# Four edits at both ends of an attention and convolution kernel on eight cores: operand depth, dummy products, last query group, column halves

## The chip, the cores and the metric

The kernel runs on the 8 cores of one Trainium2 chip, one launch. Every core works alone on its own inputs; nothing is exchanged. The time is the device time of the slowest core in microseconds (us). The engines are TensorE (PE in the rows; its weight loads are PEld), VectorE (DVE), ScalarE (ACT), GpSimd (POOL) and SyncE, whose queue issues every transfer (SPq).

## The reference

The input x is (4, 256, 64, 64). Layer 0 normalises groups of 8 channels and is an attention over the 4096 pixels of an image:

```python
x_avg = 3x3 mean of gn(x);  x_max = 3x3 maximum of gn(x)
cat = concatenate([x_avg, x_max])                 # 512 channels
feat_b, feat_c = wb @ cat + bb, wc @ cat + bc     # 32 channels each
feat_d = wd @ cat + bd                            # 256 channels
attn = softmax(feat_b^T feat_c)                   # 4096 x 4096
x = x + alpha * (feat_d attn^T) + (1 - alpha) * gn(x)
```

Layer 1 normalises again (gn), convolves every channel with a 3x3, a 5x5 and a 7x7 kernel of its own, and adds the three with softmax weights ("the gate"), which a small network finds from the mean over pixels of a pointwise product of all three: `weights = softmax(mish(g @ w_a1.T + b_a1) @ w_a2.T + b_a2)`. The output is x plus that weighted sum.

## The kernel before, in words

A core takes one image and half of its 256 channels (`OWN = 128`) as its own; it computes the attention output of all 256, since the gate needs their means, and convolves its own half. Numbers of full precision are split in a high and a low float16 part, and a product is three: high by high, high by low, low by high.

**Pools and projections (0 to about 130 us).** The pixels go through in 8 chunks of 512 (`NCH`, `CHUNK`). GpSimd makes the 3x3 sums, VectorE the 3x3 maxima (`pool_step`, L354 to L369); ScalarE normalises both (L895) and takes the high part (L904); VectorE subtracts for the low part (`low_pool`, L510). TensorE then makes, for chunk j, the queries and keys in one product of 12 terms with 64 output columns (`query_key_product`, L1048 to L1058, `qkps` on partitions 0 to 63), and the values in 48 products (`value_product`, L1072). Queries and keys are scaled by ScalarE (`query_key_high`, L912) with per-row scales that VectorE writes once (`product_scales`, L453, L455), split (L916 ScalarE, `query_key_low` L517 VectorE), and copied by six transfers a chunk (L1264) into `bq` and `ck`, where the three parts stand on 96 partitions. VectorE's own order is written out by hand: low value parts, a pool step, the next chunk's low pools, a pool step, the low query/key part, and so on. ScalarE and TensorE do likewise; all queues are in order.

**Attention (to about 545 us).** 32 query tiles of 128 by 4 key blocks of 1024 make 128 blocks. For block b: scores (L1099, 2 products), running maximum (L531, VectorE), exponentials twice (L930, L933, ScalarE), low part (L317, GpSimd), a transposing transfer (L1284, SyncE), 24 value products (L1115 to L1117) five blocks later (`LAG`), and collection (L553, L557, VectorE). Blocks 0, 1 and 2 start while the last chunks are still projected. SyncE issues the transposes after all query/key transfers. Four query tiles make a group of 512 pixels. When a group is done, TensorE turns it (`turn_sums`, 8 transposes, L1126), VectorE adds it to the residual (`x1_chunk`, L584), takes statistics (L589) and sums at the edges (`x1_edges`, L598), and SyncE stores it in DRAM (`store_x1`, L1274). The last group, chunk 6, is done after the last block.

**Gate chain (to about 562 us).** Every step waits for the one before, through a counter that `link` raises: aggregate the statistics (L739, counter value `me`), products for group means (L1173), variance, square root (ScalarE L997), means of the three convolutions from tap sums (L749 to L769, `mean_k`), hidden layer product (L1177), window scales (L1181), gate product (L1184), exponentials, the 7x7 kernel of each channel (L832 to L839, `uk`), output scales (L842 to L847, `spread_out`, product L1188). SyncE meanwhile stores the edge rows (L1290), which need the mean, and loads the windows (L1296); the kernels (L1300) after `uk`.

**Convolution.** 16 groups of 8 channels, by two: a pair. For group gi ScalarE normalises a window tile (L1008) and takes the high part (L1015), VectorE the low part (`window_low`, L807), and VectorE spreads the kernels to two banded matrices (`band`, L818, 7 taps each). TensorE makes 21 terms for each group of the pair, each group on one half of the output partitions and hence of the array's columns (L1205). ScalarE evacuates (L1022), SyncE stores (L1316, L1319). Window and band buffers are `DEPTH` = 4 groups deep: group gi waits for the convolution of pair gi // 2 - 2. Loads are `XWR` = 4 groups ahead.

`raise_clock` issues 8 products of 512 columns on constant data, whose result is not used: once before chunk 0 and once after `uk`.

Of the kernel before, what the change touches and what calls it, by code (L numbers as in the profile page):

```python
# [32 lines left out]
N = H * W  # L33
# [35 lines left out]
XWR = 4  # L69
DEPTH = 4  # L70
# [12 lines left out]
def build(nc, x, wall, w7, wpw, wa1, wa2, cols, rows, consts, spread, out):  # L83
    ctx = ExitStack()
    with ctx:
# [42 lines left out]
        qk_scale = sb("qk_scale", [64, 1])  # L128
        qk_bias = sb("qk_bias", [64, 1])
# [54 lines left out]
        def from_ring(size):  # L184
# [6 lines left out]
        xgh, xgl = (from_ring(DEPTH * NT * W // 2).bitcast(F16).rearrange("p (u t w) -> p u t w", u=DEPTH, w=W)  # L191
                    for _ in range(2))
# [8 lines left out]
        st1 = sb("st1", [P, CT, NCH, 6])  # L201
        ecol = sb("ecol", [P, CT, 6, NCH])
        esum = sb("esum", [P, CT, 6])
        emk = sb("emk", [P, CT, 3, 6])
        mk_first = sb("mk_first", [P, CT, 3])
        crow = sb("crow", [P, CT, 7, 3])
# [11 lines left out]
        tmat = flatp[:, VK:VK + DEPTH * SEG * MO // 2].bitcast(F16)\  # L218
# [86 lines left out]
        QK_ROWS = 16 * 6  # L305
# [94 lines left out]
        def _(dve):  # L400
# [42 lines left out]
            def product_scales(part):  # L443

                for i in range(part, part + 1):
# [6 lines left out]
                    q = slice(i * C8, (i + 1) * C8)  # L452
                    link(V.tensor_scalar(qk_scale[q], small[q, i:i + 1], small[q, 6 + i:7 + i],  # L453
                                         QK_TOP / (XS * WS), ALU.mult, ALU.mult))
                    link(V.tensor_scalar(qk_bias[q], col[q, BBC:BBC + 1], small[q, 6 + i:7 + i], QK_TOP,  # L455
                                         ALU.mult, ALU.mult))
# [136 lines left out]
            def x1_edges(g):  # L593

                T = V.tensor_tensor
                rows4 = x0[:, :, ts(ORDER[g], CHUNK)].rearrange("p t (r w) -> p t r w", w=W)
# [4 lines left out]
                if ORDER[g] not in (0, NCH - 1):  # L601
                    return
# [13 lines left out]
            def tap_sums():  # L616
# [6 lines left out]
                regions(V.tensor_reduce(wtaps[:], w7s[:], X, ALU.add))  # L623
                yield
# [769 lines left out]
```

## Time and profile before

| what | us |
|---|---|
| median of 3 runs (lowest, highest) | 615.14 (614.46, 615.22) |
| the profiled execution's own time | 614.91 |
| its span, slowest core (core 3) | 613.1 |
| spans of the eight cores | 609.4 to 613.1 |
| TensorE busy | 537.4 (88%) |
| VectorE busy | 472.7 (77%) |
| ScalarE busy | 423.3 (69%) |
| GpSimd busy | 354.0 (58%) |
| mean granted TensorE clock, die 0 and die 1 | 0.967, 0.969 |

The span runs from the first to the last instruction of the core; the time holds 1.8 us more around it. The granted clock is given as a share of 2.4 GHz: 1.00 is 2.4 GHz and 0.50 is 1.2 GHz. Busy shares are means over stages with different limits, so the table alone does not say what a stage waits for.

### The profile page before, as it was taken

How to read it: one execution, taken by the hardware profiler on the slowest of the kernel's cores; microseconds unless marked ns; L12 is line 12 of the kernel's file. 1: busy time of each engine (PE TensorE's matmuls, PEld its weight loads, DVE VectorE, ACT ScalarE, POOL GpSimd, SP SyncE). 2: the span in 40 equal slices, each digit the busy share in tenths (PEclk: the TensorE clock that was granted, in tenths of full speed). 3: DMA queues.
4: the chain of work that ended last, by engine and by line, in shares of the span. 5: the costliest groups of instructions: out<-in, count | busy, mean ns of one | idle time of the engine just before them, and what ended most of it. 6: DMA issues, size and time to landing. Idle time of an engine off the chain costs nothing.

```text
span 613.1 us, 11445 instructions; the slowest of 8 cores (609.4 to 613.1 us)
## 1 busy us (share of the span) xinstructions
PE 537.4 (88%) x4280; PEld 413.5 (67%) x4280; DVE 472.7 (77%) x893; ACT 423.3 (69%) x546; POOL 354.0 (58%) x189
## 2 busy tenths in 40 slices
PE   1176879969999999999999999999999999954996
PEld 0144556646888778778878878878878887842554
DVE  4989999566766997897797697688678769757554
ACT  4575788767777777678678777768768877505463
POOL 2999992136766667566666666657766766500000
PEclk9998999998999999999999999999999999985899
DMA  8400000059999999999999989989999998944342
GB/s 244 160 1 10 18 22 22 25 114 138 187 168 162 159 171 183 164 172 182 165 166 184 186 157 184 198 146 172 199 167 166 185 179 160 174 63 113 98 144 84
DMA packets 291848, 85.78 MB, mean 140 GB/s; under 512 B 284624, under 2 KB 286672, under 8 KB 291792
## 3 DMA queue, kind: packets, MB, share of 16 engines
q1 hardware_dynamic: 291792, 85.04, 74.2%
q8 instruction: 34, 0.56, 0.4%
q14 instruction: 22, 0.18, 0.1%
HBM read 9.86 MB, written 5.77 MB: 25 GB/s over the span
## 4 chain that ended last, share of the span: by engine, by line
PE 58%; DVE 22%; issue 7%; ACT 5%; POOL 4%; DMA 3%; SPq 1%; DVEq 0%; POOLq 0%; ACTq 0%
PE bank L1115 15%; PE bank L1117 14%; PE bank L1116 14%; PE score L1099 7%; POOL pbuf L317 4%; DVE state L531 3%; DVE cat L510 3%; PE score L1205 2%; PE bank L1205 2%; PE bank L1057 2%; PE bank L1126 1%; DVE pbuf L818 1%; ACT padded L933 1%; DVE ring L565 1%; DVE score L354 1%
## 5 line engine op out<-in xcount | busy, mean ns | idle before, releaser
L317 POOL TENSOR_TENSOR pbuf<-padded,pbuf 128x1024 f16<-128x1024 f32 x128 | 272.4, 2129 | 164.2 <-ACT padded L933 163.5
L1115 PE MATMUL bank<-vh,cat 128*128 128x257 f16 x1024 | 282.0, 275 | 1.7 <-DVE state L557 0.6
L1117 PE MATMUL bank<-vh,cat 128*128 128x257 f16 x1024 | 279.9, 273 | 0.0
L1116 PE MATMUL bank<-vl,cat 128*128 128x256 f16 x1024 | 278.3, 272 | 0.0
L930 ACT ACTIVATE pbuf<-score,state,escale 128x1024 f16<-128x1024 f32 x128 | 154.2, 1204 | 103.0 <-DVE state L541 86.9
L531 DVE TENSOR_REDUCE state<-score 128x1 f32<-128x1024 f32 x128 | 156.2, 1221 | 70.6 <-PE score L1099 70.2
L933 ACT ACTIVATE padded<-score,state,escale 128x1024 f32<-128x1024 f32 x128 | 153.2, 1197 | 0.0
L1115 PEld LDWEIGHTS bank<-vh,cat 128*128 128x128 f16 x1024 | 99.2, 97 | 34.9 <-issue 11.4
L1116 PEld LDWEIGHTS bank<-vl,cat 128*128 128x128 f16 x1024 | 101.1, 99 | 23.1 <-issue 0.3
L1117 PEld LDWEIGHTS bank<-vh,cat 128*128 128x128 f16 x1024 | 98.7, 96 | 15.4
L1099 PE MATMUL score<-ck,bq 96*128 96x512 f16 x256 | 76.7, 381 | 6.9 <-ACT padded L933 6.9
L557 DVE SCALAR_TENSOR_TENSOR state<-state,bank 128x257 f32<-128x257 f32 x96 | 45.6, 475 | 8.0 <-PE bank L1117 7.5
L1057 PE MATMUL bank<-cat,wqk 128*64 128x512 f16 x96 | 26.4, 432 | 17.3 <-DVE cat L510 17.3
L1099 PEld LDWEIGHTS score<-ck,bq 96*128 96x128 f16 x256 | 24.5, 98 | 12.4 <-ACT padded L933 8.3
L1057 PEld LDWEIGHTS bank<-cat,wqk 128*64 128x64 f16 x96 | 11.1, 123 | 31.1 <-DVE cat L510 14.6
L534 DVE TENSOR_SCALAR state<-state,nescale 128x1 f32<-128x1 f32 x128 | 27.4, 214 | 4.5
L895 ACT ACTIVATE ring<-ring,gbias,gscale 128x512 f32<-128x512 f32 x32 | 24.2, 804 | 5.8 <-DVE ring L369 5.2
L510 DVE TENSOR_TENSOR cat<-ring,cat 128x1024 f16<-128x1024 f32 x16 | 27.6, 1752 | 0.2 <-ACT cat L904 0.2
L936 ACT ACTIVATE state<-state 128x1 f32<-128x1 f32 x96 | 27.7, 289 | 0.0
L1072 PE MATMUL bank<-wh,cat 128*128 128x256 f16 x160 | 27.3, 273 | 0.0
L565 DVE TENSOR_SCALAR ring<-state,rden 128x256 f32<-128x256 f32 x32 | 24.5, 765 | 1.1
L1205 PE MATMUL bank<-ring,pbuf 112*64 112x504 f16 (+3 forms) x168 | 21.2, 419 | 3.4 <-DVE pbuf L818 3.4
(203 smaller groups left out, 571.4 us busy)
## 6 DMA issues: line engine op xcount, KB each, us to landing
x<-x SPq DMA_DIRECT2D x8, 512.0 KB, 11.5
ring<-x1w SPq DMA_DIRECT2D x16, 224.0 KB, 3.1
cat<-pbuf SPq DMA_TRANSPOSE x128, 4.6
x1w<-x SPq DMA_DIRECT2D x8, 256.0 KB, 2.9
out<-ring SPq DMA_DIRECT2D x8, 256.0 KB, 2.1
x1w<-x SPq DMA_DIRECT2D x14, 96.0 KB, 2.9
wpws<-wpw SPq DMA_DIRECT2D x1, 768.0 KB, 10.8
pbuf<-uker SPq DMA_DIRECT2D x16, 42.9 KB
```

Source lines behind the costliest of these rows:

```text
L317: eng.tensor_tensor(pair[:, KB:2 * KB], full[:, b % FULL, :], pair[:, 0:KB], ALU.subtract).then_inc(s_done, 1)
L510: V.tensor_tensor(catl[:, q % 2, ks, :], ring[:, kind, q % RING], cath[:, q % 2, ks, :], ALU.subtract).then_inc(s_lodve, 1)
L531: V.tensor_reduce(peak[:, b:b + 1], scored(b)[:], X, ALU.max).then_inc(s_peak, 1)
L557: V.scalar_tensor_tensor(sums, sums, corr[:, b:b + 1], acc[b % 2][:, 0:C + 1], ALU.mult, ALU.add).then_inc(s_col, 1)
L930: A(split[b % SPLIT][:, 0:KB], scored(b)[:], ACT.Exp, bias=beta[:, b:b + 1], scale=escale[:])
L933: A(full[:, b % FULL, :], scored(b)[:], ACT.Exp, bias=beta[:, b:b + 1], scale=escale[:])\
L1057: ins = MM(qkps[j % 2][0:64, :], w, m, start=(i == 0), stop=(i == len(terms) - 1))
L1099: ins = MM(scored(b)[:, ts(i, CHUNK)], bq[0:96, ts(query_tile(b), P)], ck[0:96, ts(2 * kb + i, CHUNK)], start=True, stop=True)
L1115: MM(to[:, 0:C + 1], hi, vh[:, t, 0:C + 1], start=(j == 0), stop=False)
L1116: MM(to[:, 0:C], hi, vl[:, t, :], start=False, stop=False)
L1117: ins = MM(to[:, 0:C + 1], lo, vh[:, t, 0:C + 1], start=False, stop=(j == BT - 1))
L1205: ins = MM(out3[:, :, lo:hi], tmat[0:WP, u, q].rearrange("p m c -> p (m c)"), xp[0:WP, u, :, lo + d - 3:hi + d - 3], start=(i == 0), stop= ...
```

## The change

- **Column halves.** The query/key product of a chunk is 24 products of 256 tokens: for each term, tokens 0 to 255 to partitions 0 to 63 and tokens 256 to 511 to partitions 64 to 127. `qk32`, `qkh`, `qkl` have 128 rows of 256 columns, scales and biases are written for both halves, and 12 transfers a chunk go to `bq` and `ck`.
- **Dummy products.** `raise_clock` takes a number: 18 before chunk 0; then 7 after the last turn, 9 after the group means' product, 20 after the gate product (no wait for `uk`), 10 after the output scales' product.
- **Last query group in two pieces.** Tiles 0 to 2 of the last group are turned and added before value block 126 (TensorE and VectorE, loop index `BLOCKS + LAG - 2`), tile 3 at the end. The edge sums of the first piece join `mk_first` there.
- **Gate chain.** The product of mean and tap sums goes to ScalarE (`mk_own`, two instructions) and is added later; the centre tap takes its term in `w7s` before the gate is known.
- **Operands four pairs deep.** `XWR` and `DEPTH` are 8. The windows' high and low parts take the place of `bq` and `ck`, the bands that of `vl`. Both windows' low parts and then the first bands of both are made ahead of the second bands; TensorE waits for the first bands at a pair's start and for the second ones at term 15. ScalarE evacuates two pairs behind, SyncE loads eight windows ahead of the kernels, and stores later.

The diff, outdented, with the declarations and counter numbers that follow from it left out:

```diff
-XWR = 4
-DEPTH = 4
+XWR = 8
+DEPTH = 8
...
 ck = sb("ck", [P, N], F16)
-qk32 = sb("qk32", [64, CHUNK])
-qkh = sb("qkh", [64, 2, CHUNK], F16)
-qkl = sb("qkl", [64, 2, CHUNK], F16)
+qk32 = sb("qk32", [P, CHUNK // 2])
+qkh = sb("qkh", [P, 2, CHUNK // 2], F16)
+qkl = sb("qkl", [P, 2, CHUNK // 2], F16)
...
+xgh, xgl = (a[:].rearrange("p (u t w) -> p u t w", u=DEPTH, w=W) for a in (bq, ck))
...
     return {EARLY + 1: [0], EARLY + 2: [1], EARLY + 4: [2]}.get(b, [])
+def part_of(g):
+    if g < NCH - 1:
+        return ORDER[g] * CHUNK, CHUNK, 0
+    first = ORDER[-1] * CHUNK
+    return (first, CHUNK - P, 0) if g == NCH - 1 else (first + CHUNK - P, P, CHUNK - P)
...
-            link(V.tensor_scalar(qk_scale[q], small[q, i:i + 1], small[q, 6 + i:7 + i],
...
+            for half in range(2):
+                q = slice(64 * half + i * C8, 64 * half + (i + 1) * C8)
+                link(V.tensor_scalar(qk_scale[q], small[q, i:i + 1], small[q, 6 + i:7 + i],
...
-        chunk = ts(ORDER[g], CHUNK)
-        dve.wait_ge(s_xk, CT * (g + 1))
+        start, size, inner = part_of(g)
+        chunk = slice(start, start + size)
+        dve.wait_ge(s_xk, CT * min(g + 1, NCH))
...
             dve.wait_ge(s_turn, CT * g + t + 1)
-            V.scalar_tensor_tensor(x0[:, t, chunk], aux[t][:], vdesc[:, t:t + 1],
+            V.scalar_tensor_tensor(x0[:, t, chunk], aux[t][:, inner:inner + size], vdesc[:, t:t + 1],
...
         regions(V.tensor_reduce(wtaps[:], w7s[:], X, ALU.add))
+        regions(V.tensor_scalar(wtaps[:], wtaps[:], -float(N), None, ALU.mult))
...
             collect(v)
+        if b == BLOCKS + LAG - 2:
+            for _, pieces in side:
+                for _ in pieces:
+                    pass
+            for _ in x1_chunk(NCH - 1):
+                pass
+            for _ in x1_edges(NCH - 1):
+                pass
+            missed_columns(wsum, ecol[:, :, :, NCH - 1])
+            regions(V.tensor_tensor(mk_first[:], mk_first[:], wsum, ALU.add))
...
                 break
-    for _, pieces in side:
-        for _ in pieces:
-            pass
-    for _ in x1_chunk(NCH - 1):
+    for _ in x1_chunk(NCH):
...
     mk = cols_(16, 6).rearrange("p (t k) -> p t k", k=3)
-    for _ in x1_edges(NCH - 1):
+    for _ in x1_edges(NCH):
         pass
-    missed_columns(mk, ecol[:, :, :, NCH - 1])
-    link(T(mk, mk, mk_first[:], A))
-    link(V.tensor_scalar(cols_(4, 2), me[:, :, 0], -float(N), None, M))
-    for t in range(CT):
-        link(S(mk[:, t, :], wtaps[:, t, :], cols_(4 + t), mk[:, t, :], M, A))
+    missed_columns(mk, ecol[:, :, :, NCH])
...
     hops["var"] = link.count
+    link(T(mk, mk, mk_first[:], A))
...
+    link(T(mk, mk, mk_own[:], A))
...
     link(V.tensor_scalar(kscale, kscale, KW, None, M))
-    link(T(kstd, std[:, 0:1], kscale, M))
+    centre = w7s[:, 0, :, 24]
+    link(V.tensor_scalar(centre, centre, std[:, 0:1], None, A))
...
         if gi >= DEPTH:
-            dve.wait_ge(s_cv, gi // 2 - 1)
+            dve.wait_ge(s_cv, gi // 2 - DEPTH // 2 + 1)
...
-    def band(gi):
-        dve.wait_ge(s_uld[gi], 16)
-        if gi >= DEPTH:
-            dve.wait_ge(s_cv, gi // 2 - 1)
+    def band(gi, part):
+        if not part:
+            dve.wait_ge(s_uld[gi], 16)
+            if gi >= DEPTH:
+                dve.wait_ge(s_cv, gi // 2 - DEPTH // 2 + 1)
+        qs = slice(part * TAPS, (part + 1) * TAPS)
+        rows_ = vker[0:WP, gi, :].rearrange("p (q j) -> p q j", j=WIN)[:, qs, 0:TO]
+        V.tensor_tensor(tmat[0:WP, gi % DEPTH, qs], rows_.unsqueeze(3).broadcast_to([WP, TAPS, TO, GC]),
+                        maskc[0:WP].unsqueeze(1).unsqueeze(1).broadcast_to([WP, TAPS, TO, GC]),
+                        ALU.mult).then_inc(s_tm, 1)
+    def operands(pair):
+        for gi in (2 * pair, 2 * pair + 1):
+            window_low(gi)
         for part in range(2):
-            qs = slice(part * TAPS, (part + 1) * TAPS)
-            rows_ = vker[0:WP, gi, :].rearrange("p (q j) -> p q j", j=WIN)[:, qs, 0:TO]
-            V.tensor_tensor(tmat[0:WP, gi % DEPTH, qs], rows_.unsqueeze(3).broadcast_to([WP, TAPS, TO, GC]),
-                            maskc[0:WP].unsqueeze(1).unsqueeze(1).broadcast_to([WP, TAPS, TO, GC]),
-                            ALU.mult).then_inc(s_tm, 1)
+            for gi in (2 * pair, 2 * pair + 1):
+                band(gi, part)
...
         link(S(wk[:], w7s[:, 0, k, :], gate[:, k:k + 1], wk[:], M, A))
-    link(T(wk[:, 24:25], wk[:, 24:25], kstd, A))
...
     hops["spread_out"] = link.count
-    for gi in range(2):
-        window_low(gi)
-        band(gi)
+    operands(0)
...
     hops["sout"] = link.count
-    for gi in range(2, NG):
-        window_low(gi)
-        band(gi)
+    for pair in range(1, NP):
+        operands(pair)
...
+    act.wait_ge(s_l1, hops["me"])
+    for t in range(CT):
+        A(mk_own[:, t, :], wtaps[:, t, :], ACT.Copy, scale=l1[:, 2 * t:2 * t + 1]).then_inc(s_l1a, 1)
...
         if gi >= DEPTH:
-            act.wait_ge(s_cv, gi // 2 - 1)
+            act.wait_ge(s_cv, gi // 2 - DEPTH // 2 + 1)
...
     A(l1[:, 44:47], l1[:, 40:43], ACT.Exp, bias=l1[:, 43:44]).then_inc(s_l1a, 1)
-    for gi in range(2):
+    for gi in range(4):
...
         window_high(gi)
-    for pair in range(1, NP):
+    act.wait_ge(s_l1, hops["sout"])
+    for pair in range(2, NP):
...
             window_high(gi)
-        if pair == 1:
-            act.wait_ge(s_l1, hops["sout"])
-        evacuate(pair - 1)
+        evacuate(pair - 2)
+    evacuate(NP - 2)
...
-    def raise_clock(to):
-        for _ in range(8):
+    def raise_clock(to, times):
+        for _ in range(times):
...
         for i, (w, m) in enumerate(terms):
-            ins = MM(qkps[j % 2][0:64, :], w, m, start=(i == 0), stop=(i == len(terms) - 1))
+            for half in range(2):
+                tokens = ts(half, CHUNK // 2)
+                ins = MM(qkps[j % 2][ts(half, 64), 0:CHUNK // 2], w, m[:, tokens],
+                         start=(i == 0), stop=(i == len(terms) - 1))
...
     def turn_sums(g):
-        pe.wait_ge(s_on, NB * (g + 1))
-        if g:
+        _, size, inner = part_of(g)
+        first, last = inner // P, (inner + size) // P
+        pe.wait_ge(s_on, NB * min(g, NCH - 1) + last)
+        if 0 < g < NCH:
...
         for t in range(CT):
-            for nb in range(NB):
+            for nb in range(first, last):
...
     pe.wait_ge(s_whi, 1)
-    raise_clock(bank[3])
+    raise_clock(bank[3], 18)
...
             turn_sums((b - LAG - 1) // GBLOCKS - 1)
+        if b == BLOCKS + LAG - 2:
+            turn_sums(NCH - 1)
...
             values_of(v)
-    turn_sums(NCH - 1)
+    turn_sums(NCH)
...
     pe.wait_ge(s_exp, BLOCKS)
+    raise_clock(acc[3], 7)
...
     MM(tiny[:, 0:4], gmat, l1[:, 0:4], start=True, stop=True).then_inc(s_l1p, 1)
+    raise_clock(acc[3], 9)
...
     MM(aux[1][:, 0:3], hbc[:], wa2s[:], start=True, stop=True).then_inc(s_l1p, 1)
-    pe.wait_ge(s_l1, hops["uk"])
-    raise_clock(acc[3])
+    raise_clock(acc[3], 20)
...
        start=True, stop=True).then_inc(s_l1p, 1)
+    raise_clock(acc[3], 10)
...
         pe.wait_ge(s_xgl, 2 * pair + 2)
-        pe.wait_ge(s_tm, 4 * pair + 4)
+        pe.wait_ge(s_tm, 4 * pair + 2)
         for i, (q, xp) in enumerate(terms):
+            if q == TAPS + order[0]:
+                pe.wait_ge(s_tm, 4 * pair + 4)
...
             for half, dst, i, part in parts:
-                sp.dma_start(dst[ts(i, C8), ts(j, CHUNK)], part[ts(half, C8), j % 2, :])\
-                    .then_inc(s_qk[j % 2], 16)
+                for u in range(2):
+                    sp.dma_start(dst[ts(i, C8), ts(2 * j + u, CHUNK // 2)], part[ts(2 * u + half, C8), j % 2, :])\
+                        .then_inc(s_qk[j % 2], 16)
...
         nonlocal stored
-        sp.wait_ge(s_x1, CT * g + 1)
+        sp.wait_ge(s_x1, CT * (g + (g == NCH - 1)) + 1)
...
     sp.wait_ge(s_l1, hops["uk"])
-    for gi in range(4):
+    def store(pair):
+        sp.wait_ge(s_y, pair + 1)
+        sp.dma_start(out[pair], yo[:, pair % 2, :]).then_inc(s_out[pair % 2], 16)
+    for gi in range(XWR):
...
         if gi % 2:
-            pair = gi // 2 - 2
-            sp.wait_ge(s_y, pair + 1)
-            sp.dma_start(out[pair], yo[:, pair % 2, :]).then_inc(s_out[pair % 2], 16)
-    for pair in (NP - 2, NP - 1):
-        sp.wait_ge(s_y, pair + 1)
-        sp.dma_start(out[pair], yo[:, pair % 2, :]).then_inc(s_out[pair % 2], 16)
+            store((gi - XWR) // 2)
+    for pair in range(NP - XWR // 2, NP):
+        store(pair)
...
```

## Rows read from the trace of the kernel before

**Rows 1.** Busy time by stage: stretch, length, busy us by engine (instructions), PEclk, DMA share, GB/s

```profile
60.00:110.00 50.00, 42.55 (x302) 29.88 (x301) 49.06 (x58) 40.63 (x67) 35.31 (x22) 0.96 0.08 21
...
200.00:540.00 340.00, 338.19 (x2832) 273.01 (x2829) 270.69 (x531) 254.26 (x287) 223.00 (x105) 1.00 1.00 173
540.00:560.00 20.00, 7.05 (x50) 5.95 (x50) 13.62 (x56) 4.44 (x8) 0.00 (x0) 0.71 0.33 78
```

**Rows 2.** The page's groups, query/key product: busy us, mean ns | idle before, releaser

```profile
L1057 PE MATMUL bank<-cat,wqk 128*64 128x512 f16 x96 | 26.4, 432 | 17.3 <-DVE cat L510 17.3
...
L1057 PEld LDWEIGHTS bank<-cat,wqk 128*64 128x64 f16 x96 | 11.1, 123 | 31.1 <-DVE cat L510 14.6
```

**Rows 3.** Timeline of VectorE, front: start us, us, instruction, [idle before <-releaser]

```profile
30.80 0.20 DVE L453 TENSOR_SCALAR qk_scale<-small 32x1 f32<-32x1 f32 x1
...
83.10 1.18 DVE L517 TENSOR_TENSOR qkl<-qk,qkh 64x512 f16<-64x512 f32 x1
...
101.38 0.68 DVE L517 TENSOR_TENSOR qkl<-qk,qkh 64x512 f16<-64x512 f32 x1
```

**Rows 4.** Timeline of SyncE's queue, ScalarE and TensorE, 121 to 148 us

```profile
121.37 1.13 SPq L1264 DMA_DIRECT2D ck<-qkh  x2
...
125.09 26.48 SPq L1284 DMA_TRANSPOSE cat<-pbuf  x7
```

```profile
124.56 1.20 ACT L930 ACTIVATE pbuf<-score,state,escale 128x1024 f16<-128x1024 f32 x1 [2.70 <-DVE state L541]
```

```profile
136.55 1.03 PE L1099 MATMUL score<-ck,bq 96*128 96x512 f16 x2 [3.52 <-ACT padded L933]
...
147.25 0.61 PE L1099 MATMUL score<-ck,bq 96*128 96x512 f16 x2 [1.14 <-ACT padded L933]
```

**Rows 5.** Busy time by stretch, columns as in rows 1

```profile
70.00:72.00 2.00, 0.11 (x1) 0.11 (x2) 2.00 (x2) 1.62 (x3) 1.92 (x2) 1.00 0.00 0
...
136.00:142.00 6.00, 5.45 (x24) 3.55 (x25) 3.32 (x9) 5.34 (x7) 4.42 (x3) 0.50 0.38 73
```

**Rows 6.** Timeline of VectorE, TensorE and SyncE's queue, 539 to 561 us

```profile
539.98 0.48 DVE L557 SCALAR_TENSOR_TENSOR state<-state,bank 128x257 f32<-128x257 f32 x1 [2.16 <-PE bank L1117]
543.26 0.48 DVE L557 SCALAR_TENSOR_TENSOR state<-state,bank 128x257 f32<-128x257 f32 x1 [2.80 <-PE bank L1117]
...
545.15 1.41 DVE L584 SCALAR_TENSOR_TENSOR x<-bank,vdesc,x 128x512 f32<-128x512 f32 x2 [0.82 <-PE bank L1126]
546.59 1.29 DVE L589 BATCH_NORM_STATS2 st<-x 128x6 f32<-128x512 f32 x2
...
550.54 0.48 DVE L752 SCALAR_TENSOR_TENSOR l<-wtaps,l 128x3 f32<-128x3 f32 x2
```

```profile
544.38 1.09 PE L1126 MATMUL bank<-cst,ring 128*128 128x128 f32 x8 [1.16 <-DVE ring L565]
```

```profile
560.34 3.09 SPq L1300 DMA_DIRECT2D pbuf<-uker  x4
```

**Rows 7.** Busy time by stretch, columns as in rows 1

```profile
548.50:549.00 0.50, 0.00 (x0) 0.00 (x0) 0.43 (x3) 0.00 (x0) 0.00 (x0) 0.52 1.08 212
...
572.00:573.00 1.00, 1.00 (x10) 0.55 (x8) 0.00 (x0) 0.00 (x0) 0.00 (x0) 0.79 0.00 0
```

**Rows 8.** Timeline of the convolution, 563 to 610 us

```profile
563.29 1.16 DVE L818 TENSOR_TENSOR pbuf<-pbuf,maskc 112x448 f16<-112x448 f16 x2 [0.88 <-DMA pbuf<-uker]
...
566.27 12.12 PE L1205 MATMUL bank<-ring,pbuf 112*64 112x512 f16 x84 [2.03 <-DVE pbuf L818]
...
579.78 9.11 PE L1205 MATMUL score<-ring,pbuf 112*64 112x512 f16 x84 [1.39 <-DVE pbuf L818]
...
609.80 0.78 ACT L1022 ACTIVATE ring<-score,sout 128x512 f32<-128x512 f32 x1 [3.68 <-PE score L1205]
```

**Rows 9.** SyncE's window loads, and the stretch of their transfers (columns as in rows 1)

```profile
554.71 1.74 SPq L1296 DMA_DIRECT2D ring<-x1w  x4
```

```profile
556.00:560.00 4.00, 0.58 (x2) 0.50 (x2) 2.87 (x14) 2.32 (x4) 0.00 (x0) 0.50 0.79 216
```

More of the change, by code:

```diff
@@ L127, in build @@
         epst = sb("epst", [P, 1])
-        qk_scale = sb("qk_scale", [64, 1])
-        qk_bias = sb("qk_bias", [64, 1])
+        qk_scale = sb("qk_scale", [P, 1])
+        qk_bias = sb("qk_bias", [P, 1])
         vdesc = sb("vdesc", [P, CT])
@@ L200, in build @@
         edge_rows = sb("edge_rows", [P, EDGE * W])
-        st1 = sb("st1", [P, CT, NCH, 6])
-        ecol = sb("ecol", [P, CT, 6, NCH])
+        st1 = sb("st1", [P, CT, NCH + 1, 6])
+        ecol = sb("ecol", [P, CT, 6, NCH + 1])
         esum = sb("esum", [P, CT, 6])
@@ L205, in build @@
         mk_first = sb("mk_first", [P, CT, 3])
+        mk_own = sb("mk_own", [P, CT, 3])
         crow = sb("crow", [P, CT, 7, 3])
@@ L304, in build @@
         hops = {}
-        QK_ROWS = 16 * 6
+        QK_ROWS = 16 * 12
         def wait_low(eng, b):
@@ L451, in product_scales @@
                     link(V.reciprocal(small[:, 6 + i:7 + i], small[:, 4 + i:5 + i]))
-                    q = slice(i * C8, (i + 1) * C8)
-                    link(V.tensor_scalar(qk_scale[q], small[q, i:i + 1], small[q, 6 + i:7 + i],
-                                         QK_TOP / (XS * WS), ALU.mult, ALU.mult))
-                    link(V.tensor_scalar(qk_bias[q], col[q, BBC:BBC + 1], small[q, 6 + i:7 + i], QK_TOP,
-                                         ALU.mult, ALU.mult))
+                    for half in range(2):
+                        q = slice(64 * half + i * C8, 64 * half + (i + 1) * C8)
+                        link(V.tensor_scalar(qk_scale[q], small[q, i:i + 1], small[q, 6 + i:7 + i],
+                                             QK_TOP / (XS * WS), ALU.mult, ALU.mult))
+                        link(V.tensor_scalar(qk_bias[q], col[q, BBC:BBC + 1], small[q, 6 + i:7 + i], QK_TOP,
+                                             ALU.mult, ALU.mult))
                 if not part:
@@ L595, in x1_edges @@
                 T = V.tensor_tensor
-                rows4 = x0[:, :, ts(ORDER[g], CHUNK)].rearrange("p t (r w) -> p t r w", w=W)
+                start, size, _ = part_of(g)
+                rows4 = x0[:, :, start:start + size].rearrange("p t (r w) -> p t r w", w=W)
                 for i, e in ((0, W - 3), (3, 0)):
@@ L600, in x1_edges @@
                 yield
-                if ORDER[g] not in (0, NCH - 1):
+                if g > 1:
                     return
@@ L735, in cols_ @@
                 return l1[:, a:a + n]
-            dve.wait_ge(s_x1st, NCH)
+            dve.wait_ge(s_x1st, NCH + 1)
             me = cols_(0, 4).rearrange("p (t v) -> p t v", v=2)
@@ L760, in _ @@
             hops["var"] = link.count
+            link(T(mk, mk, mk_first[:], A))
             for t in range(CT):
                 link(S(mk[:, t, :], wcount[:, t, :], mean[:, t:t + 1], mk[:, t, :], M, A))
-            dve.wait_ge(s_l1a, 1)
+            dve.wait_ge(s_l1a, 2)
+            link(T(mk, mk, mk_own[:], A))
+            dve.wait_ge(s_l1a, 3)
             link(V.reciprocal(r, std))
@@ L775, in _ @@
             hops["spread_in"] = link.count
-            bound, kscale, kstd, oscale = cols_(53), cols_(54), cols_(55), cols_(56)
+            bound, kscale, oscale = cols_(53), cols_(54), cols_(56)
             link(T(bound, wmax[:], std[:, 0:1], A))
@@ L789, in _ @@
             hops["hid"] = link.count
-            dve.wait_ge(s_l1a, 2)
+            dve.wait_ge(s_l1a, 4)
             link(S(hid(35), hid(34), 2.0, hid(34), A, M))
@@ L825, in _ @@
             hops["logits"] = link.count
-            dve.wait_ge(s_l1a, 3)
+            dve.wait_ge(s_l1a, 5)
             link(V.tensor_reduce(cols_(47), cols_(44, 3), X, A))
@@ L911, in query_key_high @@
                     act.wait_ge(s_qkl, j)
-                A(qk32[:], qkps[j % 2][0:64, :], ACT.Identity, bias=qk_bias[:], scale=qk_scale[:]).then_inc(s_qk32, 1)
+                A(qk32[:], qkps[j % 2][:, 0:CHUNK // 2], ACT.Identity, bias=qk_bias[:], scale=qk_scale[:]).then_inc(s_qk32, 1)
                 act.wait_ge(s_qk32, j + 1)
```

6 lines of the change are left out of this document (2 added, 4 removed).

## The prediction

> **What bounds the kernel now.** I read the table by stage first [rows 1]. Between 200 and 540 us TensorE is busy 338.2 of 340 us at full clock: the 128 score and value blocks, some 3.1 us each, are products end to end, and the diff leaves them alone. What can move lies on either side. From 60 to 110 us VectorE is busy 49.1 of 50 us (maxima of the 3x3 pool and the low halves), and TensorE waits for it. After it, to some 150 us, comes a relay of query/key product, ScalarE, VectorE and exponentials, in which each waits for the one before; I followed it in the timeline. From 540 to 560 us TensorE is busy 7.1 of 20 us, at a mean clock of 0.71: the gate chain, a relay of tiny operations. Behind it stands the convolution, 566.27 to 609.8 us [rows 8]: two pairs, a pause, two pairs, and the first pair at half clock.
>
> **Front: queries and keys in column halves.** Twelve products of 64 output columns over 512 tokens take 2.79 us at full clock (the row's mean of 432 ns holds the first two chunks at half clock) [rows 2]. Now there are 24 over 256 tokens, two of each term side by side on the two halves of the array. No row has this shape. The nearest is the convolution, whose halves also write 64 columns each: 84 products in 9.11 us at full clock are 217 ns for a pair of halves of 512 columns, one stream's time for two [rows 8]. So the lower bound is 12 x 0.109 = 1.3 us. The upper bound is the weight load: 24 loads, recorded at 106 to 123 ns for 64 columns [rows 2], make 2.5 us or more if no two overlap. I take 1.5 us, near the convolution row, since there 84 loads of the same width fit in 9.11 us beside the products. The Trainium skill (TensorE: Matmul & The Clock Gate, LDWEIGHTS) says that a load's time goes with its columns, columns over 1.2 GHz; 64 columns are then 53 ns, 24 loads 1.3 us, and the product would stay at its lower bound, the front at its full gain. The recorded loads are twice as long; taken one after another they cost 1.0 us of the sum.
>
> ScalarE's two steps behind it (0.77 and 0.63 us) and VectorE's subtraction now cover 256 columns of 128 rows instead of 512 of 64. The subtraction takes 1.18 us beside GpSimd and 0.68 us without it [rows 3]; half the columns save 0.3 to 0.5. Five of them lie ahead of the end of the pools: -1.9 us. Against that stand four more small VectorE operations of 0.20 us plus 0.04 of hand-over, since scales and biases are written for both halves: +1.0. Net -0.9 us when TensorE becomes the limit at about 101 us.
>
> From there I walked the relay. Query/key product 5 ends at 101.5 (before 103.7), value products 5 at 106.8, product 6 at 108.9, product 7 starts at 113.35, held by VectorE's low halves of chunk 7, which wait for ScalarE, and ends at 114.9. The exponentials of block 1 start at 121.7 instead of 124.56 [rows 4]: of the three products' 3.9 us, 1.9 reach this point, the rest is lost in hand-overs. Those of block 3 end at 133.7 instead of 136.5. Here the clock comes in: TensorE idles 3.52 us ahead of score block 5 [rows 4], the clock falls to 0.50, and value block 1 runs at it, its 24 products at 0.21 us instead of 0.11, 2.5 us lost [rows 5]. With score block 5 at 133.7 and value block 0 ending at 133.2 the idle time is 0.5 us; a stretch of 2.8 us around 70 to 72 us left the clock at 1.00 [rows 5]. So block 8's scores, at 147.25 before [rows 4], start at 141.5: 0.9 + 1.9 + 2.5 and 0.4 of ScalarE's shorter steps, **-5.7 us**, with 4.7 if the product takes 2.5 us and 3.0 if the clock falls anyway.
>
> SyncE's queue pays for this. It issues 12 transfers a chunk instead of 6, at 0.57 to 0.60 us each [rows 4]: 7.2 us a chunk where chunks come every 9 to 10 us, so it keeps up until the last. Chunk 7's high part is ready at 118.9, eight issues end at 123.7, four more at 126.1, and only then comes the first transpose, at 125.09 before [rows 4]. It lands some 4.4 us later, 130.5, and value block 0 starts there, 0.3 us later than before. Score block 3 needs the last keys, at 128.0; the running maximum behind it is held by other work until 129.4. So the 1.0 us on the queue costs nothing yet; past some 1.4 us more it would. The 18 dummy products at the front (8 before) fill 35.5 to 43.2 us at half clock, and the first real product waits for VectorE until 43.5: nothing on the path.
>
> **Tail: last query group in two pieces.** Three of the four tiles of the last group are turned, added and measured before value block 126. TensorE pays six of its eight transposes there, 6 x 0.136 = 0.8 us. The collections of blocks 126 and 127 stand 3.28 us apart where a block takes 2.65, so it had 0.6 us of wait for the last transfer: +0.2 us. VectorE's part, some 3.5 us, has its idle stretches of 2.16 and 2.80 us there [rows 6]. Behind the last value block stand then two transposes instead of eight, and 128 columns instead of 512: 544.38 to 547.89 us (transposes to the first sum 0.8, sums 1.41, statistics 1.29) [rows 6] become 0.4, 0.65 and 0.5: -1.95 us.
>
> **Gate chain.** Two sums (0.48 [rows 6]), one scalar step and one addition (some 0.2 each) leave the chain, one addition comes: with the edges of 2 rows instead of 8, -0.65 us. The centre tap is no longer added at the end (0.2), and the products run at full clock (0.2): -0.4. ScalarE gets two copies and perhaps its table load between the aggregated statistics and the square root; if so, these end some 0.4 us behind the variance, under 0.9 us of other VectorE work: nothing. So the kernels are written at 557.5 instead of 560.3.
>
> SyncE issues eight window loads instead of four ahead of them: 1.74 us for four [rows 9], so 3.5 from about 552.3, done before 557.5. Their transfers are another matter: the four took a share of 0.79 of 4 us and a little ahead of it, some 0.86 us of all 16 DMA engines each [rows 9], so eight last until 560.0; the first kernels, landing 2.95 us after issue before [rows 6, 8], land at 560.6 either way. The convolution then starts after the first band of both windows (2 x 0.58) and not after four bands and a subtraction: 562.0 against 566.27, **-4.3 us** with all the above.
>
> **Dummies and the clock.** Before, the clock falls at 548.7, 3.3 us after the transposes, and comes back at 572.3 [rows 7]; pairs 0 and 1 take 12.12 us, later ones 9.11 [rows 8]. Now 7, 9, 20 and 10 dummies of 0.217 us fill the chain; its longest idle stretch, between the hidden product and the second gate product, is some 2.3 us, under the 2.8 that left the clock up. **-3.0 us.** In TensorE's own queue 7 end 1 us before the statistics, 9 one us before the means, 20 (4.3 us) as `spread_out` is ready, 10 (2.2 us) at 561.5, just ahead of the bands. At full clock they delay nothing.
>
> **Eight windows deep.** Three pauses of 1.39 (the row shown), 1.33 and 1.33 us, each for VectorE, which could not write bands while both pairs' were in use [rows 8]. With four pairs of room VectorE needs 3.7 us a pair (four bands, 2 x 1.16 [rows 8], and two subtractions of about 0.68 [rows 3]) and ScalarE no more, against TensorE's 4.56: they stay ahead, **-4.05 us**. Stores go out later in SyncE's queue, but have 4.5 us each. After the last product all stays as it is.
>
> **Sum.** -5.7 - 4.3 - 3.0 - 4.05 = -17.0 against the profiled execution's 614.91 us (span 613.1): 597.9. That execution is 0.23 below the median of 615.14; on that scale 598.1 us.
>
> **Rivals.** (A) *The column halves bring no speed*, because loads of 64 columns run one after another, or hand-overs eat it: only VectorE's 0.9 us and the shorter ScalarE steps arrive. If the clock still falls before value block 1, the front gives 1.5 to 2 us: 602. For it: the recorded load time [rows 2]. Against: the convolution. 0.20. (B) *The dummies don't hold the clock.* If it falls in the stretch before the 20 dummies, they run at 0.427 us; the clock returned 5 to 6 us after work began before [rows 5, 7], so seven run at full clock, `spread_out`'s product is at 561.5, and the convolution starts at 564.0, then at full clock: +2.0, 600; if it falls only then, +3, 601. 0.13. (C) *Kernels behind windows*: if a window load holds the engines 1.3 us rather than 0.86, the kernels land 3.5 us later: 601.5. 0.07. (D) **Slower**: SyncE's queue becomes the front's limit. If each of the 96 query/key issues takes over 0.98 us, the first transpose is 17 us late and the whole gain is gone; at 1.2 us the time is 636. The rows show 0.51 to 0.60 whatever the size, so 0.03.
>
> **Numbers.** The forecast case holds 0.57. All with A, B and C together would be some 606; a gain larger than summed (a faster relay, no delay at the last value block) reaches 595. Range 594.5 to 604. A measurement tells 0.2%, 1.2 us, from no change: faster by more 0.95, within 0.02, slower 0.03.
>
> **What would show it.** The query/key product at 1.3 to 1.6 us; the clock at 1.00 from 130 to 140 us; score block 8 near 141.5; the clock at 1.00 from 545 (minus the shift) to the end; one unbroken run of products of 36.5 us in the convolution; three pauses gone. Wrong if the twelve terms take 2.5 us, if the first transpose is issued past 128 us, or if the last idle stretch before the convolution shows dummies at 0.43 us.

## The result and the profile after

The changed kernel takes 608.22 us (median of 4 runs, 607.88 to 608.89), the kernel before 615.12 in the same comparison (614.46 to 615.22). The ratio is 0.989, with a 95% interval of 0.9876 to 0.9905: 6.9 us faster. The forecast was 598.1, range 594.5 to 604.0, so the direction held and the size did not: 17 us were summed and 7 came. The profiled execution took 608.89 us with a span of 607.1 on its slowest core, now core 7. In the other three executions the slowest core was 6 or 2, with 606.1 to 606.4 us.

No further kernel was run for this study. What follows is read from the two traces, and the tests are comparisons between the eight cores of each: they run the same program at slightly different phases, so where one core has a step earlier than another, the trace shows whether the next step follows. Four edits that would settle more are named below, as open.

The page of the changed kernel, its first lines and the query/key product (busy us, mean ns | idle before, releaser), which answer to [rows 2]:

```profile
span 607.1 us, 11783 instructions; the slowest of 8 cores (601.5 to 607.1 us)
...
PE 534.5 (88%) x4424; PEld 418.3 (69%) x4424; DVE 476.9 (79%) x904; ACT 420.5 (69%) x548; POOL 352.9 (58%) x189
...
L1084 PE MATMUL bank<-cat,wqk 128*64 128x256 f16 x192 | 14.6, 312 | 21.6 <-DVE cat L518 21.6
...
L1084 PEld LDWEIGHTS bank<-cat,wqk 128*64 128x64 f16 x192 | 11.4, 125 | 24.7 <-DVE cat L518 21.2
```

TensorE is busy 534.5 us instead of 537.4. Of the chain that ended last, by engine and by line, the page says:

```profile
PE 64%; DVE 25%; issue 4%; DMA 3%; ACT 2%; SPq 2%; POOL 0%; DVEq 0%; ACTq 0%
```

Two entries in it are new for a reader of the kernel before: `SPq L1301`, SyncE's queue at the query/key transfers, and `DMA pbuf<-uker`, the kernels' landing.

Spans and granted clock of two of the eight cores:

```profile
core 1: 601.5 us, clock 0.974
...
core 7: 607.1 us, clock 0.974
```

Core 1 is 5.6 us shorter than core 7. The time is that of core 7, so part of the question is what happened on it alone.

**Where the 7 us came from.** I put seven marks on every core in both traces: the first transpose's issue, the start of GpSimd's fourth last low part (this stands for the attention's progress just ahead of its end), the last collection, the issue of the kernels, the first band, the convolution's start, the last evacuation. The stretches between marks, mean of eight cores, and for the slowest core of each trace (core 3 before, core 7 after):

| stretch | forecast | measured, mean | slowest core |
|---|---|---|---|
| start to fourth last low part (front) | -5.7 | -0.03 | -0.55 |
| to the last collection | +0.2 | +2.43 | +3.69 |
| to the kernels' issue (last piece, gate chain) | -3.0 | -2.68 | -2.64 |
| issue to first band (landing) | +0.15 | +1.89 | +2.80 |
| first band to convolution's start | -1.6 | -1.65 | -1.67 |
| convolution to last evacuation | -7.05 | -7.26 | -7.64 |
| sum | -17.0 | -7.30 | -6.01 |

The marks before, on the mean, are 519.55, 541.76, 558.84, 561.76, 564.73 and 607.88 us; after, 519.52, 544.16, 558.56, 563.37, 564.69 and 600.58. (Forecasts are the terms of the prediction sorted into these stretches.) Three rows hold within 0.35 us. Three are off by 5.7, 2.2 and 1.7 us, and these make the 9.7 us that are missing. The slowest core is 1.3 us worse than the mean. Its -6.01 us is the difference of the two profiled executions (614.91 and 608.89); the 6.9 us above are the difference of the medians.

### The profile page after: what moved, and what is told of

It is laid out like the page before. It is cut to its first block, busy times and chain, and to the rows that moved or that the text cites. A ratio compares the mean times of both kernels' runs of the same rounds, so it can differ in the third digit from the quotient of the medians.

```text
span 607.1 us, 11783 instructions; the slowest of 8 cores (601.5 to 607.1 us)
## 1 busy us (share of the span) xinstructions
PE 534.5 (88%) x4424; PEld 418.3 (69%) x4424; DVE 476.9 (79%) x904; ACT 420.5 (69%) x548; POOL 352.9 (58%) x189
## 4 chain that ended last, share of the span: by engine, by line
PE 64%; DVE 25%; issue 4%; DMA 3%; ACT 2%; SPq 2%; POOL 0%; DVEq 0%; ACTq 0%
PE bank L1143 17%; PE bank L1145 16%; PE bank L1144 16%; PE score L1127 8%; DVE state L539 4%; DVE cat L518 3%; PE bank L1241 3%; PE score L1241 3%; PE bank L1156 1%; DVE ring L573 1%; SPq L1301 1%; DVE state L565 1%; DVE score L373 1%; DVE score L361 1%; DMA pbuf<-uker 1%
## 5 line engine op out<-in xcount | busy, mean ns | idle before, releaser
L1084 PE MATMUL bank<-cat,wqk 128*64 128x256 f16 x192 | 14.6, 312 | 21.6 <-DVE cat L518 21.6
L549 DVE TENSOR_SCALAR state<-state 128x1 f32<-128x1 f32 x96 | 20.6, 214 | 3.4
(208 smaller groups left out, 606.1 us busy)
```

## The comparisons

**1. The front: does SyncE's queue set it, or the relay of products and exponentials?** If the relay sets it, a core whose exponentials are earlier has score block 3 earlier. If the queue does, score block 3 follows the last query/key issue and nothing else. Core 7 of the changed kernel, timeline of SyncE's queue, ScalarE and TensorE, which answers to [rows 4]:

```profile
118.32 2.35 SPq L1301 DMA_DIRECT2D bq<-qkl  x2
120.72 2.43 SPq L1301 DMA_DIRECT2D ck<-qkh  x4
...
125.66 1.20 SPq L1301 DMA_DIRECT2D ck<-qkl  x2
...
128.21 25.50 SPq L1321 DMA_TRANSPOSE cat<-pbuf  x8
```

```profile
121.21 1.20 ACT L952 ACTIVATE pbuf<-score,state,escale 128x1024 f16<-128x1024 f32 x1 [2.87 <-DVE state L549]
...
132.34 1.20 ACT L952 ACTIVATE pbuf<-score,state,escale 128x1024 f16<-128x1024 f32 x1 [5.30 <-DVE state L549]
```

```profile
129.46 1.86 PE L1127 MATMUL score<-ck,bq 96*128 96x512 f16 x4 [6.32 <-DMA bq<-qkl]
132.94 0.40 PE L1143 MATMUL bank<-vh,cat 128*128 128x257 f16 x1 [1.61 <-DMA cat<-pbuf]
...
137.76 0.60 PE L1127 MATMUL score<-ck,bq 96*128 96x512 f16 x2
```

The same instructions on core 3 of the changed kernel:

```profile
122.54 1.21 ACT L952 ACTIVATE pbuf<-score,state,escale 128x1024 f16<-128x1024 f32 x1 [2.87 <-DVE state L549]
```

```profile
128.26 24.85 SPq L1321 DMA_TRANSPOSE cat<-pbuf  x8
```

```profile
129.51 1.86 PE L1127 MATMUL score<-ck,bq 96*128 96x512 f16 x4 [5.04 <-DMA bq<-qkl]
```

The exponentials of block 1 start at 121.21 us on core 7 and at 122.54 on core 3: 1.33 apart. The first transpose is issued at 128.21 and 128.26, and score block 3 starts at 129.46 and 129.51. The relay's lead of 1.33 us is lost entirely. On all eight cores score block 3 starts 1.22 to 1.25 us behind the end of the query/key issues (marked by the first transpose's issue), though those themselves spread from 126.12 to 128.42. Before the change it started 1.75 to 1.83 us behind that mark and TensorE had no idle time in front of it; the next wait, 2.25 us for ScalarE's exponentials, was that of score block 4. Core 3 of the kernel before, score blocks 3 and 4:

```profile
126.91 0.60 PE L1099 MATMUL score<-ck,bq 96*128 96x512 f16 x2
129.77 0.60 PE L1099 MATMUL score<-ck,bq 96*128 96x512 f16 x2 [2.25 <-ACT padded L933]
```

So in the changed kernel the transfers of chunk 7 set the start of score block 3, and TensorE stands idle for 4.4 to 6.3 us in front of it. Where the queue is late enough, VectorE's running maximum of block 3 waits as well, 1.54 us on core 7:

```profile
130.58 1.23 DVE L539 TENSOR_REDUCE state<-score 128x1 f32<-128x1024 f32 x1 [1.54 <-PE score L1127]
```

On core 0, where score block 3 starts at 128.16, the same maximum starts at 129.66, straight behind VectorE's own work. The queue's own rows show why it is late: on core 7 it goes from chunk 5 to chunk 6 to chunk 7 without a gap, 36 issues from 103.41 to 128.09 us, 0.69 us each with the stalls between them. Chunk 7's high part is ready at 117.86 us (the activation ending then on ScalarE), but the low part of chunk 6 leaves the queue only at 120.67.

The idle stretch then costs a second time. Busy time by stretch on core 7, columns as in rows 1:

```profile
123.00:126.00 3.00, 0.15 (x2) 0.00 (x0) 0.69 (x1) 3.00 (x5) 2.12 (x1) 1.00 0.11 27
126.00:130.00 4.00, 0.54 (x2) 0.28 (x3) 1.90 (x4) 1.04 (x3) 2.12 (x1) 0.65 0.19 44
130.00:134.00 4.00, 2.39 (x10) 0.91 (x8) 3.28 (x6) 1.66 (x2) 0.00 (x0) 0.50 1.11 205
134.00:138.00 4.00, 4.00 (x22) 2.82 (x21) 2.80 (x4) 3.01 (x4) 3.03 (x2) 0.57 0.88 165
```

TensorE is idle from 123.2. The clock is still 1.00 to 126, 0.65 on the mean of 126 to 130, and 0.50 when the work is back: score blocks 3 and 4 in 1.86 us and the first value block with a product every 0.21 us instead of 0.11. Core 1, whose queue was the earliest (first transpose at 126.12), has the same fall: 0.55 from 127 to 131, 0.60 from 131 to 135. Score block 5 starts at 137.76 on core 7, where it stood at 136.55 on core 3 before [rows 4]. There the half clock lay on value block 1 instead; it was moved by one block and not removed. The cores of the kernel before did not all lose as much as core 3, the one that the forecast was read from: score block 8 started at 143.76 to 147.25 us, 145.31 on the mean, latest on core 3. In the changed kernel it starts at 143.04 to 145.67, 144.70 on the mean, and at score block 12 the means are 158.04 before and 157.98 after.

From the first transpose to the fourth last low part the cores are 2.9 us quicker than before on the mean (391.97 us against 394.88; 1.4 to 4.4 us core by core). From the start to the first transpose they are 2.9 us slower (127.55 against 124.67). That is the front's zero, in two halves. Core 1, whose first transpose was the earliest, is also the earliest at the fourth last low part, 517.86 us, 1.7 ahead of the mean. Whether 2.9 us would come back with an idle queue is not shown, since no run had one, and neither is how the loss divides between the queue and the clock.

**2. The attention's end: a late collection, on every core.** Core 7, timeline of VectorE, GpSimd and TensorE:

```profile
523.64 1.23 DVE L539 TENSOR_REDUCE state<-score 128x1 f32<-128x1024 f32 x1 [0.24 <-DVE l L650]
...
528.62 1.31 DVE L661 TENSOR_TENSOR mk_first<-mk_first,l 128x6 f32<-128x6 f32 x1
529.96 2.81 DVE L582 TENSOR_SCALAR x<-x,res 128x512 f32<-128x512 f32 x2
532.69 1.09 DVE L565 SCALAR_TENSOR_TENSOR state<-state,bank 128x257 f32<-128x257 f32 x2
...
546.40 0.48 DVE L565 SCALAR_TENSOR_TENSOR state<-state,bank 128x257 f32<-128x257 f32 x1 [1.78 <-PE bank L1145]
```

```profile
527.78 2.13 POOL L317 TENSOR_TENSOR pbuf<-padded,pbuf 128x1024 f16<-128x1024 f32 x1 [2.09 <-ACT padded L955]
530.24 2.25 POOL L317 TENSOR_TENSOR pbuf<-padded,pbuf 128x1024 f16<-128x1024 f32 x1 [0.33 <-ACT padded L955]
```

```profile
533.31 0.34 PE L1143 MATMUL bank<-vh,cat 128*128 128x257 f16 x1 [2.02 <-DVE state L565]
```

Core 3 of the kernel before, the same instructions:

```profile
529.27 1.00 DVE L650 TENSOR_TENSOR mk_first<-mk_first,l 128x6 f32<-128x6 f32 x1
530.30 1.00 DVE L574 TENSOR_SCALAR x<-x,res 128x512 f32<-128x512 f32 x2
531.22 0.47 DVE L557 SCALAR_TENSOR_TENSOR state<-state,bank 128x257 f32<-128x257 f32 x1
```

```profile
528.12 2.13 POOL L317 TENSOR_TENSOR pbuf<-padded,pbuf 128x1024 f16<-128x1024 f32 x1 [1.87 <-ACT padded L933]
530.89 2.40 POOL L317 TENSOR_TENSOR pbuf<-padded,pbuf 128x1024 f16<-128x1024 f32 x1 [0.64 <-ACT padded L933]
```

VectorE's residual of the last query group is two operations on float32 in SBUF. Before, both together took 1.00 us on every core, the second begun just ahead of GpSimd's last low part (530.77 against 530.89 on core 3). Now GpSimd's operation starts at 530.24, after the first residual and ahead of the second. The two take 2.81 us, and the second ends 0.28 us behind the end of GpSimd's 2.25 us. The collection queued behind them comes at 532.69; TensorE needs it to free the accumulators, and idles 2.02 us. All eight cores of the changed kernel show the 2.81 us and an idle time of 2.01 or 2.02; none of the eight before does. The Trainium skill (SBUF — State Buffer, Who interferes with whom) says that VectorE's second pair of ports is also GpSimd's, that tensor_scalar, which both residuals are, can run in a mode that uses it, and that the instruction which issues first then holds the pair for its whole length while the other is blocked, not slowed. The trace agrees: 2.81 - 1.00 = 1.81 us lost to an operation of 2.25 that had just begun. The other 0.2 us of TensorE's 2.02 is the pair's later start, 9.44 us behind the fourth last low part and not 9.23. The tiny addition ahead is held too, in both kernels: it ends 0.02 us behind GpSimd's second last operation (528.62 and 1.31 against 527.78 and 2.13; before 529.27 and 1.00 against 528.12 and 2.13).

What brought them together is a phase. Measured from the fourth last low part (521.07 on core 3 before, 520.52 on core 7 after), GpSimd's second last starts 7.05 us on before and 7.26 after, its last 9.82 before and 9.72 after. GpSimd's idle time between the two shrank from 0.64 to 0.33 us. The rows lead one step further: VectorE idles 0.24 us ahead of the running maximum of block 126 (the line at 523.64), which it did not before, so that block's exponentials and low part come later, and those of block 127 do not. Why that wait appears is open. The rival, that the six new transposes ahead of value block 126 cost the time, has its price in the rows too: 0.82 us of TensorE at 540.26 on core 7, as forecast, and 2.2 us are to be explained beyond that.

On two cores this stall took the clock along. Busy time of the same stretch on core 0 and on core 6, 533 to 537 us:

```profile
533.00:537.00 4.00, 4.00 (x39) 3.52 (x37) 0.43 (x1) 0.00 (x0) 0.00 (x0) 1.00 1.02 197
```

```profile
533.00:537.00 4.00, 4.00 (x24) 2.97 (x22) 0.55 (x2) 0.00 (x0) 0.00 (x0) 0.59 1.10 213
```

Core 0 runs 39 products and core 6 runs 24 in 4 us. Both had idled 2.01 us; the clock fell on cores 6 and 7 and held on the other six. Their last collections come 16.15 and 16.16 us behind the start of GpSimd's last low part, those of the cores with an unbroken clock 14.50 us: 1.65 us for the fall, and it helps to make core 7 the slowest.

**3. The landing of the kernels, and the dummies.** Core 7, timeline of TensorE, SyncE's queue and VectorE, which answers to [rows 6, 8, 9]:

```profile
557.27 0.58 PE L1218 MATMUL bank<-wa2s,hbc 64*128 64x3 f32 x2 [2.35 <-DVE hbc L814]
557.79 5.90 PE L1071 MATMUL score<-wh,identh 128*128 128x512 f16 x20
563.53 0.30 PE L1221 MATMUL score<-spread_out,spr 128*128 128x32 f32 x2
563.67 2.32 PE L1071 MATMUL score<-wh,identh 128*128 128x512 f16 x10
567.90 0.41 PE L1241 MATMUL bank<-bq,vl 112*64 112x512 f16 x2 [1.91 <-DVE vl L836]
```

```profile
555.27 3.61 SPq L1333 DMA_DIRECT2D ring<-x1w  x8
560.84 6.08 SPq L1337 DMA_DIRECT2D pbuf<-uker  x8
```

```profile
562.22 1.29 DVE L825 TENSOR_TENSOR ck<-ring,bq 112x512 f16<-112x512 f32 x2
566.59 2.23 DVE L836 TENSOR_TENSOR vl<-pbuf,maskc 112x448 f16<-112x448 f16 x4 [3.08 <-DMA pbuf<-uker]
```

The kernels are issued at 560.84 us and the first band starts at 566.59, having waited 3.08 us for them: 5.75 from issue to use, 2.95 before. The mean of eight cores is 4.81 against 2.92. The window loads ahead of them show the load on the transfer engines. Issues from 550 to 562 us, core 3 and then core 7 (last column: median us from issue to landing):

```profile
ring<-x1w SPq DMA_DIRECT2D x8, 224.0 KB, 5.3
```

```profile
ring<-x1w SPq DMA_DIRECT2D x8, 224.0 KB, 7.3
```

The eight window loads landed after 5.3 us on core 3 and 7.3 us on core 7; the kernels took 4.21 and 5.75 us. In order of the windows' landing the eight cores are 5.3, 5.5, 5.6, 5.9, 6.0, 6.2, 6.7, 7.3 us, and the kernels' time from issue to first band on the same cores is 4.21, 4.48, 4.28, 4.54, 4.49, 4.90, 5.80, 5.75. They rise together, with small exceptions. The landings of the single windows make it sharper. The first band starts 0.14 to 0.29 us behind the landing of the eighth window on seven cores (566.30 and 566.59 on core 7) and 0.03 ahead of it on core 6. Before, with four windows, it started 2.5 to 2.9 us behind the landing of the fourth. So the first kernels now land with the last window. This speaks for kernels that wait behind windows, and against a landing time of the kernels' own; it is a comparison, not an edit. The distance from the first window's issue to the kernels' issue is 5.37 to 5.59 us on all cores, so the spread is not in the issues.

The dummies. Busy time by stretch on core 7, columns as in rows 1:

```profile
555.00:557.00 2.00, 0.00 (x0) 0.00 (x0) 1.40 (x9) 0.20 (x1) 0.00 (x0) 1.00 0.27 82
557.00:559.00 2.00, 1.73 (x5) 0.92 (x6) 1.12 (x7) 0.65 (x2) 0.00 (x0) 0.57 0.95 172
559.00:561.00 2.00, 2.00 (x7) 0.74 (x6) 1.76 (x8) 1.94 (x4) 0.00 (x0) 0.58 0.79 199
561.00:563.00 2.00, 2.00 (x11) 0.92 (x10) 1.79 (x8) 0.38 (x1) 0.00 (x0) 1.00 1.00 309
```

TensorE idles 2.35 us ahead of the gate product at 557.27 (2.36 on core 0), and the clock falls there, on all eight cores: the 20 dummies take 5.90 us on core 7, the least, and 6.66 on core 0, the most, not 4.3. It is back at 1.00 from 561 us on. On core 7 the dummies cost nothing: the last ten end at 566.0 us, the first bands are ready at 567.7, so TensorE waits 1.91 us more for VectorE. Had the kernels landed after 2.95 us as before, the convolution could have started at 565.1, ahead of the last dummy's end, and 0.9 us of the 2.8 would have gone to the dummies instead. The other cores have less room. From the last dummy to the convolution are 1.21 us on core 0, 0.52 on core 2, 0.37 on core 6, and 0.10 or nothing on cores 1, 3, 4 and 5. Core 3:

```profile
561.86 2.32 PE L1071 MATMUL score<-wh,identh 128*128 128x512 f16 x10
564.12 0.41 PE L1241 MATMUL bank<-bq,vl 112*64 112x512 f16 x2
```

There the late kernels and the slow dummies end together, and either alone would have held the convolution about as long.

**4. The convolution.** Waits of TensorE from 560 to 605 us on core 7 (us in total, times, longest), and its last evacuation, which answers to [rows 8]:

```profile
PE bank L1241 <- DVE vl L836: 1.9, 1, 1.9
```

```profile
603.79 0.78 ACT L1047 ACTIVATE ring<-score,sout 128x512 f32<-128x512 f32 x1 [3.68 <-PE score L1241]
```

One wait at the start and none afterwards, against a start at half clock and three pauses of 1.39, 1.33 and 1.33 us before. From the first product to the last evacuation are 35.89 us on each of the eight cores within 0.02, 43.15 before on the mean.

**Not tried.** These edits of the changed kernel would each test one cause alone. None was run, and what stands beside them is an estimate from the rows above.

The transfers of `bq` from the high part of chunks 6 and 7 go to ScalarE's queue, four issues of 0.61 us less in each chunk. If the queue sets the front, the first transpose comes some 4.9 us earlier, to its value before or better, and TensorE's idle time ahead of score block 3 goes under 2 us; if not, score block 3 stays past 128 us.

```diff
+def high_rows(j):
+    act.wait_ge(s_qkh, j + 1)
+    for i in (0, 2):
+        for u in range(2):
+            act.dma_start(bq[ts(i, C8), ts(2 * j + u, CHUNK // 2)], qkh[ts(2 * u, C8), j % 2, :])\
+                .then_inc(s_qk[j % 2], 16)
```

The residual of the last group moves behind GpSimd's last low part. Worth 2.0 us on six cores and 3.7 on cores 6 and 7, if the ports are the cause.

```diff
 yield from missed_first()
-yield from residual_part(NCH - 1)
...
+if b == BLOCKS + LAG - 3:
+    for _ in residual_part(NCH - 1):
+        pass
```

SyncE issues four windows, four kernels, then the rest by turns. Worth no more than the dummies leave while they run at half clock: 0.5 us on the mean of eight cores, 1.9 on core 7, nothing on cores 3 and 4.

```diff
-for gi in range(XWR):
+for gi in range(4):
     load_windows(gi)
...
-for gi in range(XWR):
+for gi in range(4):
+    load_kernels(gi)
+for gi in range(4, XWR):
+    load_windows(gi)
     load_kernels(gi)
```

The fourth takes the column halves back alone, with six transfers a chunk. If comparison 1 is right it costs under 1 us, for the front gave nothing.

## Why the prediction was right or wrong

**Column halves, the product: right.** 24 products of 256 tokens take 1.50 us at full clock (one row of the timeline of core 7, `112.46 1.50`), the value taken, against 2.79 before [rows 2]. The weight loads are recorded at 125 ns each, as before, and 24 of those would be 3.0 us; they fit in 1.50 beside the products. By the rule of the Trainium skill (TensorE: Matmul & The Clock Gate, LDWEIGHTS), columns over 1.2 GHz, a load of 64 columns is estimated at 53 ns. The trace is consistent with that: 24 loads in 1.50 us are 62 ns each at most, if they run one after another. Rival A's premise, that the halves bring no speed, is refuted; a gain of the front as small as its own, or smaller, came about in another way.

**The relay up to block 1: right.** Its exponentials were put at 121.7 us and start at 121.21 on core 7; on the mean of eight cores they are 2.7 us earlier than before, against 2.9 forecast.

**SyncE's queue, the step that failed most.** The text said of the queue that "it keeps up until the last", had chunk 7's eight issues begin at 118.9 us, and the first transpose at 126.1. The queue did not keep up: it was already full from chunk 5 on, and chunk 7 waited for chunk 6 until 120.67. The error is twofold. That "chunks come every 9 to 10 us" does not hold at the end: the last high parts of the kernel before start 8.4 and 7.8 us apart on core 3 (104.54, 112.94 and 120.72 us), and the prediction's own relay has the last three products end at 101.5, 108.9 and 114.9. In the changed kernel chunk 6's high part could be issued only at 112.14, when chunk 5's low part had ended at 112.09; and with 36 issues at 0.69 us and not at 0.60 the queue needs 8.2 us a chunk and not 7.2. The first transpose came at 127.55 on the mean and 128.21 on core 7, which is 1.4 to 2.1 us past the forecast, at and beyond the margin that the text gave ("past some 1.4 us more it would").

**And a second failure behind it, in the same paragraph.** Even the forecast's own times gave TensorE nothing to do from the last value product (123.2) to the last keys (128.0): 4.8 us. The text asked whether that lateness holds up the running maximum behind score block 3, found that it doesn't, and costed it at nothing. It did not ask what an idle TensorE does to the clock, though one paragraph up it had blamed 3.52 us of idle time ahead of block 5 for exactly that. That "the idle time is 0.5 us" was said of block 5, which was the wrong block to look at. The price, "3.0 if the clock falls anyway", stood there; with 4.8 us of idle time it was the case to expect. Its own margin of 1.4 us for the running maximum was well judged: core 7's queue is 2.1 us late, and the maximum waits. Score block 8, put at 141.5, starts at 145.67 on core 7 and at 143.04 on the best core. Forecast -5.7, measured 0.0. The lateness of the queue and the fall of the clock are both shown; that together they account for all of the 5.7 is argued.

**The last value blocks: a size that no term covered.** The turn of the first piece was costed (0.82 us measured, 0.8 forecast) and the total of +0.2 us left out the collision of two engines that the diff doesn't touch there. Measured +2.43. The text listed nothing of VectorE and GpSimd at that place; in the kernel before, the second residual began only about 0.1 us ahead of GpSimd, and a shift of 0.3 us was enough.

**Last piece and gate chain: right, 0.3 us short.** Forecast -3.0, measured -2.68 from the last collection to the kernels' issue.

**Landing: rival C happened, at over half its price.** That the first kernels "land at 560.6 either way" was the step. The estimate of 0.86 us of all engines for each window came from four windows; from the first issue to the landing of the eighth window are 9.5 to 11.1 us, where the text allowed 7.7 (552.3 to 560.0). The landing time of the windows themselves rose from some 3.4 us (median of the six from 553 to 566 us, core 3 before) to 5.3 to 7.3. Rival C asked for 3.5 us more and had 0.07 of chance; 1.9 came on the mean and 2.8 on the slowest core.

**Dummies: rival B happened, and its cost was hidden.** The clock did fall in the stretch ahead of the 20. The forecast leaned on one stretch of 2.8 us that had left the clock up [rows 5]; stretches of 2.35 us took it down here. The -3.0 us of the convolution at full clock came all the same, since the 20 and 10 dummies brought the clock back in time. That B added nothing is luck, since the late kernels held the convolution as long as the slow dummies did, or longer. No run shows the convolution without them, so what they are worth rests on the start at half clock before [rows 8].

**Eight windows deep: right.** Three pauses gone; with the clock, -7.26 against -7.05.

**Rival D** had the right place, SyncE's queue, and the wrong price: it asked for issues of 0.98 us to decide, where 0.69 us and no gap were enough to take the front's whole gain, though not to make the kernel slower.

**The range** took in rivals A, B and C one at a time, and its 604 left no room for a front of zero together with C. The 606 of all three stands in the text, but the measured 608.2 is made of other parts, and that they lie near each other is luck: the front gave nothing where A left it 1.5 to 2 us, C came at half its price, B added nothing, and 2.2 us are a collision that no rival held.

## What to carry to other kernels

When a stage is made faster, check each queue that feeds the next against the new pace and not the old, and begin from how full it already is. Where a gap is found harmless because nothing waits for it, ask also which engine is idle in it and what that does to the clock. Where two costs end at the same point, as the landing and the dummies did, mending one alone brings only what the other leaves. Two engines that share a port can be kept apart by a phase of some tenths of a microsecond; before a change upstream, list the places where they come near each other, and move the flexible one.

## What the runs showed of the hardware that was not expected

- The granted clock after 2.01 us of idle time fell on cores 6 and 7 and held on cores 0 to 5, in one execution of one program; after 2.35 to 2.36 us it fell on all eight. The kernel before had a stretch of 2.8 us at 1.00 [rows 5]. The length of one idle stretch alone does not say what the clock does.
- The residual of 128x512 float32 takes 0.53 us alone and 2.35 us at most beside GpSimd (16 of them on core 7: median 1.11; before, on core 3: median 0.54).
- An issue on SyncE's queue takes 0.60 us in a run of them, but 2 of them can take 2.35 us and 4 can take 3.73 with a stall between: 0.69 on the mean of 36. What the queue waits for in those stalls the trace does not show.
- Window loads of 224 KB, eight in a row, land after 5.3 us on one core and 7.3 on another, with the same instructions at the same spacing.
